# Perceiver block with cross-attention: the order of the key-side work written out per step, contexts split one batch later

**Profile.** How to read it: one execution, slowest core, us unless ns; L and a number is a source line. 1 busy time by engine, 2 the same in 40 slices (tenths; PEclk the granted TensorE clock), 3 DMA queues, 4 the chain that set the end, 5 groups by cost and what they waited for, 6 DMA issues and landing times. The chain is left out here.

```text
span 1631.9 us, 54151 instructions
## 1 busy us (share of the span) xinstructions
PE 1543.6 (95%) x23612; PEld 1145.6 (70%) x23612; DVE 1050.5 (64%) x2162; ACT 966.0 (59%) x1713; POOL 284.4 (17%) x229
## 2 busy tenths in 40 slices
PE   5989999999999999999999999999998689999997
PEld 3557777777776777777776767777666478888886
DVE  5476566666666666666666666666787656666651
ACT  3456666666666666666666666666655345455442
POOL 4441111112221111111122111111100201111100
PEclk9989999999999999999999999999999789999999
DMA  6434444444444444444444443444430200000000
GB/s 208 135 117 114 115 118 120 113 116 111 138 108 105 106 115 115 118 117 118 112 119 132 106 106 106 114 120 118 110 89 19 78 1 7 7 7 7 7 7 13
DMA packets 84251, 150.70 MB, mean 92 GB/s; under 512 B 41744, under 2 KB 50208, under 8 KB 84016
## 3 DMA queue, kind: packets, MB, share of 16 engines
q1 hardware_dynamic: 82896, 146.65, 33.9%
q10 hardware_dynamic: 1120, 0.59, 0.1%
HBM read 64.29 MB, written 4.19 MB: 42 GB/s over the span
## 5 line engine op out<-in xcount | busy, mean ns | idle before, releaser
L779 DVE TENSOR_REDUCE mx<-ring 128x1 f32<-128x512 f32 x768 | 487.7, 684 | 224.7 <-PE ring L934 224.4
L741 ACT ACTIVATE PR<-sc 128x512 f32<-128x512 f32 (+1 forms) x832 | 451.3, 598 | 77.8 <-PE sc L962 73.7
L962 PEld LDWEIGHTS sc<-QS,KS 128*128 128x128 f16 (+1 forms) x3328 | 216.9, 99 | 61.9 <-ACT PR L741 2.9
L962 PE MATMUL sc<-QS,KS 128*128 128x128 f16 (+1 forms) x3328 | 255.5, 220 | 2.4 <-ACT PR L741 1.5
L934 PE MATMUL ring<-KS,QS 96*128 96x512 f16 x768 | 251.5, 383 | 4.3 <-DVE mx L779 4.2
L978 PE MATMUL out_ps<-PR,V 128*32 128x64 f32 x13312 | 251.6, 221 | 3.2 <-issue 0.2
L198 DVE SCALAR_TENSOR_TENSOR Kl<-ring,bk_c,Kh 128x512 f16<-128x512 f32 x240 | 152.2, 634 | 155.8 <-ACT Kh L193 155.7
L978 PEld LDWEIGHTS out_ps<-PR,V 128*32 128x32 f32 x13312 | 205.0, 110 | 63.4 <-ACT PR L741 34.8
L205 ACT COPY V<-ring 128x512 f32<-128x512 f32 (+1 forms) x217 | 120.6, 556 | 194.5 <-PE ring L186 194.5
L193 ACT ACTIVATE Kh<-ring,bk_c 128x512 f16<-128x512 f32 x240 | 143.1, 596 | 150.6 <-PE ring L171 145.4
L678 POOL TENSOR_TENSOR split<-ctx_w,split 128x1024 f16<-128x1024 f32 (+1 forms) x60 | 102.8, 1713 | 436.6 <-ACT split L704 427.4
(11 more groups left out here) (206 smaller groups left out, 2129.3 us busy)
## 6 DMA issues: line engine op xcount, KB each, us to landing
ctx_w<-in_ctx_T SPq DMA_DIRECT2D x32, 1601.0 KB, 7.5
KS<-Kh SPq DMA_DIRECT2D x512, 100.1 KB, 2.2
KS<-Kl SPq DMA_DIRECT2D x256, 100.1 KB, 2.2
QS<-q_rows SPq DMA_DIRECT2D x192, 16.0 KB, 1.9
xN<-in_x SPq DMA_DIRECT2D x4, 512.0 KB, 10.5
out_dram<-res SPq DMA_DIRECT2D x8, 256.0 KB, 2.2
q_rows<-qh SPq DMA_DIRECT2D x2, 512.0 KB, 3.0
q_rows<-ql SPq DMA_DIRECT2D x2, 512.0 KB, 4.0
```

What stands on the lines that cost most here:

```text
L741: act.activation(PR[p_buf(b, t)][0:m, 512 * (j % 2):512 * (j % 2) + 512], sc[j % SC][0:m, :], ACT.Exp).then_inc(exped, 1)
L779: dve.tensor_reduce(mx[:, p, g:g + 1], bank[:, :], AX.X, ALU.max).then_inc(out_ring["B"], 1)
L962: last = pe.matmul(sc[j % SC][0:r, P * i:P * i + P], KS[b.par][:, p, P * t:P * t + r], QS[b.n % 3][:, p, :], start=True, stop=True)
```

**Old kernel.**

- time, median of 3 runs: 1634.34 us (1633.53 to 1636.67)
- the profiled execution's own time: 1633.72 us
- its span: 1631.9 us
- mean granted TensorE clock: 0.983 of full speed
- PE busy: 1543.6 us, 95% of the span
- DVE busy: 1050.5 us, 64%
- ACT busy: 966.0 us, 59%
- POOL busy: 284.4 us, 17%
- 400 to 500 us: PE, DVE, ACT busy: 98.89, 65.54, 66.81 us
- 400 to 500 us: granted clock, DMA share: 1.00, 0.42

**Task.**

```python
# x: (32, 64, 256), ctx: (32, 1601, 256), 16 heads of 16
def xattn(Q, ctx):                       # the part that the change touches
    q = split_heads(Q @ W_Q + b_Q)
    k = split_heads(ctx @ W_K + b_K)
    v = split_heads(ctx @ W_V + b_V)
    weights = softmax(einsum('bhqd,bhkd->bhqk', q, k) / sqrt(16), axis=-1)
    out = einsum('bhqk,bhkd->bhqd', weights, v)
    return merge_heads(out) @ W_O + b_O

x = x + xattn(layernorm(x), ctx)
x = x + rwkv(layernorm(x))               # time mix and channel mix, the tail
x = x + ternary_ffn(layernorm(x))        # ternary weights w_fc and w_proj, the tail
```

**Modification.** The spreading by cost is replaced by a written table. Each string of `STEPS` is one step, and `P` says where in the step the products stand (`AHEAD`). `DUE` keeps the products of two tiles in each odd step, and those of the last two tiles move into step 12, behind its uses. V's uses lie in steps 0 to 10 in place of 0 to 5, F moves from step 3 to step 12, M from step 11 to step 12.

The context of batch b+2 is split in steps 1 to 4 of batch step b; before, the context of b+3 was split in steps 5 to 8 of it. The load of w_proj waits for one split less and goes to another half of the buffer, the ternary work of w_proj is spread over two batch steps (29 and 30) in place of one, and the tail turns w_proj first and w_fc second.

```diff
-USES = key_side_order()
+STEPS = (
+    "V0", "V1 B00 B01 P", "B02 V2 B10 B11 B12", "P B20 B21 B22", "V3 B30 B31", "P B32 R0 B40", "V4 B41 B42",
+    "B50 P B51 B52", "K00 K01 V5 B60 B61", "P B62 B70 B71", "K02 V6", "B72 R1 P K03 K10", "M K11 K12 F K13 P")
+
+
+def read_steps():
+    uses, slots, ahead = [], [], []
+    for step in STEPS:
+        words = step.split()
+        ahead.append(words.index("P") if "P" in words else 0)
+        slots.append([])
+        for word in words:
+            if word != "P":
+                slots[-1].append(len(uses))
+                uses.append((word[0],) + tuple(int(d) for d in word[1:]))
+    return uses, slots, ahead
+
+
+USES, SLOTS, AHEAD = read_steps()
+DUE = {t: range(max(t - 2, 0), t) for t in range(1, KT, 2)}
+DUE[KT - 1] = range(KT - 2, KT)
...
-SLOTS = in_slots()
-
-FIRST_SPLITS = {0: 0, 1: 1, 2: 2, 3: 3}
-SPLITS = {5: 0, 6: 1, 7: 2, 8: 3}
-
-
-PREPARED = {(NB - 3, 0): [(1, 0)], (NB - 3, 1): [(1, 1), (1, 2)], (NB - 3, 2): [(1, 3)], (NB - 3, 4): [(1, 4)],
-            (NB - 3, 5): [(1, 5)], (NB - 3, 6): [(1, 6)], (NB - 3, 8): [(1, 7)], (NB - 3, 9): [(1, 8)],
-            (NB - 3, 10): [(1, 9)]}
+SPLITS = {1: 0, 2: 1, 3: 2, 4: 3}
+
+
+PREPARED = {(NB - 3, 0): [(1, 0)], (NB - 3, 1): [(1, 1), (1, 2)], (NB - 3, 4): [(1, 3)], (NB - 3, 6): [(1, 4)],
+            (NB - 3, 10): [(1, 5)],
+            (NB - 2, 0): [(1, 6)], (NB - 2, 4): [(1, 7)], (NB - 2, 6): [(1, 8)], (NB - 2, 8): [(1, 9)]}
...
-                sp.wait_ge(ctx_split, NB * NG)
+                sp.wait_ge(ctx_split, (NB - 1) * NG)
                 sp.dma_start(nat[1], w["w_proj"].rearrange("(r p) n -> p r n", p=P)).then_inc(nat_in[1], 16)
-                sp.dma_start(low_v, w["v"]).then_inc(low_in, 16)
...
                 load_rows(fixed(NB - 2))
+                sp.wait_ge(ctx_split, NB * NG)
+                sp.dma_start(low_v, w["v"]).then_inc(low_in, 16)
...
-                        if b.back == 0 and t in FIRST_SPLITS:
-                            split(r, FIRST_SPLITS[t])
-                        if b.n + 3 < NB and t in SPLITS:
-                            split(fixed(b.n + 3), SPLITS[t])
+                        if r is not None and t in SPLITS:
+                            split(r, SPLITS[t])
...
                         uses = SLOTS[t] if q is not None else []
-                        first = (len(uses) + 1) // 2
-                        for n in uses[:first]:
+                        for n in uses[:AHEAD[t]]:
                             key_use(q, r, n)
-                        if t % 2:
-                            for before in range(max(t - 2, 0), t):
-                                products(b, before)
+                        for before in DUE.get(t, ()):
+                            products(b, before)
                         if t == 2 and q is None:
                             spread_totals(prev, ring[3])
-                        for n in uses[first:]:
+                        for n in uses[AHEAD[t]:]:
                             key_use(q, r, n)
-                    for before in (KT - 2, KT - 1):
-                        products(b, before)
```

More of the change, by code:

```diff
@@ L52 @@
 SC = 3
[L55 to L74, removed]
-USES = key_side_order()
+STEPS = (
[15 more added lines that the diff above has]
+DUE[KT - 1] = range(KT - 2, KT)
 COUNT = {k: sum(u[0] == k for u in USES) for k in "KVBRMF"}
-COST = {"F": 0.1, "K": 1.28, "V": 1.3, "B": 0.45, "R": 0.4, "M": 0.3}
 def numbered(uses):
@@ L267, in perceiver_kernel @@
         natural = [split0[:, 0:NHC * D].rearrange("p (r n) -> p r n", n=D),
-                   ctx_w[:, third:third + NC * HID].rearrange("p (r n) -> p r n", n=HID)]
+                   ctx_w[:, 0:NC * HID].rearrange("p (r n) -> p r n", n=HID)]
         low = split0[0:16, NHC * D:NHC * D + HID + 17]
@@ L1289, in keep_turned @@
                     if b < 4:
-                        k, i = b // 2, b % 2
+                        act.copy(wfp[:, 2 * b:2 * b + 2, :], in_two(turning(b))).then_inc(w_kept, 1)
+                    else:
+                        k, i = (b - 4) // 2, b % 2
                         act.copy(wfc[:, k, 512 * i:512 * i + 512], turning(b)[:, :]).then_inc(w_kept, 1)
-                    else:
-                        h = 2 * (b - 4)
-                        act.copy(wfp[:, h:h + 2, :], in_two(turning(b))).then_inc(w_kept, 1)
                 def entry(s, g):
@@ L1672, in turn_weights @@
                     if b < 4:
-                        k, i = b // 2, b % 2
+                        for h in range(2):
+                            for o in range(NC):
+                                at = P * (2 * b + h)
+                                last = pe.transpose(bank[:, D * h + P * o:D * h + P * o + P],
+                                                    natural[1][:, o, at:at + P], ident[:])
+                    else:
+                        k, i = (b - 4) // 2, b % 2
                         pe.matmul(bank[:, :], low_v[:, P * k:P * k + P], mix[:, 512 * i:512 * i + 512],
@@ L1678, in turn_weights @@
                                              start=False, stop=(h == 3), skip_group_check=True)
[L1679 to L1684, removed]
                     last.then_inc(w_turned, 1)
```

**Effect.** Run time went down by 1.5%.

| | before | after |
|---|---|---|
| time, median | 1635.51 us (1633.53 to 1636.69) | 1611.13 us (1608.44 to 1612.47) |
| ratio of the times | | 0.985, 95% interval 0.9832 to 0.9868 |
| span of the profiled execution | 1631.9 us | 1610.3 us |
| one batch in the steady state | 37.36 us | 36.29 us |
| start of the last batch's last scores | 1258.08 us | 1227.31 us |

The change makes the kernel 1.5% faster.

A forecast was written before the change was run, and what follows sets the result against it. TensorE was taken to bound the attention. From 1635.51 us, 34.5 us in the loop and perhaps 3 in the last batches made 37 at best, less some 4 given back: 1601 us, 8 in 10 between 1592 and 1620.

The forecast's parts named there:

- The two waits: TensorE's recurring short waits inside an attention batch, in step 10 and at the batch's end; both should go, 1.15 us a batch.
- 0.51 us at the batch's end: Last products wait for the exponentials right behind the last scores: 1.61 us where the same 64 matmuls take 1.10.
- 0.64 us at the bunched maxima of step 10: In step 10 VectorE frees the ring late behind bunched maxima, so R and K start late: 0.17 + 0.47 us lost.
- F's finish at the batch's end: VectorE must finish F, evict once more and select before the next products, with only about 0.5 us to spare.
- the four maxima of step 2: Step 2 now has four maxima; part of the reason for giving back some 4 us of the gain.
- Splitting later costs nothing: The later context split ends several microseconds before the first K use in step 8, off TensorE's path; cost nothing.
- The last three batches: Ternary work holds up maxima in batch step 29, one wait 1.30 us; spreading it over two steps saves perhaps 3 us.
- 34.5 for the loop: Gain in the attention loop from removing both recurring waits: 1.15 us a batch over 30 batches.
- The 4 us set aside for new waits: Some 4 us given back for step 2's four maxima and VectorE's added work at the batch's end.

**Why the prediction came out right on the time, and which of its steps missed.**

The prediction was 1601 us with a range of 1592 to 1620, the measured time 1611.1. The main cause of the gain is the one forecast: TensorE bounds the attention, and the written order takes out its short waits inside a batch. A batch fell from 37.36 to 36.29 us, 1.06 us by the unrounded starts, 29.7 us over 28 batches. With only the old order written back into the table the batch took 37.56 us and the kernel 1646.7 us, so the batch's gain is the order's and nothing else's.

**The two waits went, and their sum held as a total, in part by luck.** The prediction read 0.51 us at the batch's end (64 products in 1.61 us where 1.10 do) and 0.64 us at the bunched maxima of step 10, 1.15 in all, and 1.06 came. In the changed kernel both are gone. Two terms were missing and nearly made up for each other. A wait of 0.11 us in step 4, behind the finish of F (the use with a finished batch's totals), went as well. M, the use that turns the maxima, had stood right ahead of the products of step 11 and overlapped with them; behind the last scores it costs 0.27 us more. The wait at the end is backed by a run: with the last products alone put right behind the last scores again the batch took 37.19 us, and its trace shows 0.59 us of waiting for exponentials and some 0.4 us for VectorE's selection.

**The split between causes did not hold.** Built up from the old order with the new split, late products alone gave 0.25 us (37.56 to 37.31), moving F behind them gave 0.66 (to 36.65), and spreading V and the maxima gave 0.36 (to 36.29). The later split took 0.20 back. These parts depend on one another. Most of F's 0.66 undoes what the later split had done to F in step 3: the waits in step 4 were 0.11 us before, and 0.57 to 0.72 with the new split. Taken out of the changed kernel, late products are worth 0.90, and F's place 3.5, of which some 1.1 are the clock's.

**F was booked on the wrong side.** The prediction counted F's finish at the batch's end as a burden on VectorE and set aside some 4 us for that and for the four maxima of step 2. Neither cost anything that shows: through a whole batch of the steady state TensorE's starts show no wait at a maximum or at a selection. With the new split the order needs F away from step 3. With F alone put back there the kernel took 1707.0 us, 4.4% more than the kernel before the change. VectorE's finish of F ran beside GpSimd's split, one of its multiplications took 1.99 us in the median in place of 0.29, and TensorE stood for 2.1 to 2.4 us at the ring. In 19 of 28 batches the granted clock then fell too, to 0.96 over the batch, and these took 40.0 to 40.5 us, against 38.5 to 38.9 at the full clock. What F would cost in step 3 of the new order with the split elsewhere was not run.

**"Splitting later costs nothing" was wrong.** The step asked only whether the split is ready for the first K use. It did not ask what runs beside it. GpSimd's subtractions of about 2 us moved from steps 5 to 8 into steps 1 to 4, where F's finish stood. With the old order and the new split the multiplication in that finish took 0.82 us in the median over 26 batches where it takes 0.29, and the batch 0.20 us more.

**The tail was not priced at all; this is the step that kept 9 us of the gain.** The diff swapped the order in which the tail turns its two weight matrices, and the prediction passed over it. From the last scores to the end it went from 373.8 to 383.0 us. With w_fc first again and all else as changed it is 373.0 us, and the kernel takes 1601.9 us. VectorE's wait for the first exponentials grew from 2.1 to 6.7 us and that for nT from 0.43 to 5.8, since ScalarE has to copy pieces of w_fc ahead of each, and TensorE needs 2.14 us for such a piece at the full clock and 4.0 at half. Before, those pieces were turned while VectorE was at a layernorm and TensorE had nothing else to do: TensorE was busy for 10.00 of 10 us from 1268 and again from 1278; after, for 7.24 and 7.79 in the two stretches that answer to them. The clock takes part: over the first 73.6 us behind the last scores the mean granted clock was 0.77 before, 0.70 in the changed kernel and 0.77 again with w_fc first. How much of the 9.2 us is the clock and how much the queue behind ScalarE was not separated.

**The last three batches** were to save 3 us by spreading the ternary work. From the start of batch step 29 to the last scores it was 87.77 us before and 87.20 after, a gain of 0.57. Step 29, from its start to that of step 30, fell from 40.99 us (1170.31 to 1211.30) to 39.14 (1140.11 to 1179.25). Step 30 rose from 30.41 (to 1241.71) to 30.59 (to 1209.84), and step 31 up to its last scores from 16.37 to 17.47. TensorE's listed waits there did not go, they only moved: 6.1 us before, 7.1 after, the longest 1.3 and 2.0.

The numbers together: 0.5 up to the second batch, 29.7 in 28 batches and 0.6 in the last three, less 9.2 in the tail, are the 21.6 us by which the span fell. The forecast's 34.5 for the loop was 4.8 too high, half of it as it counted 30 batches where 28 gained steadily, half as each gained 1.06 and not 1.15; its 3 for the last batches was 2.4 too high; and it had no term for the tail. The 4 us set aside for new waits, which did not come, brought the sum closer than its reasons deserved. That the time with the tail's old order, 1601.9 us, is nearly the 1601 forecast is luck of this kind.

**What to carry to other kernels.**

Where one engine bounds a loop and seems 99% busy, its starts, laid beside the pace of each kind of instruction, show the waits that an order can win. Here their sum, 1.15 us, came within a tenth of the 1.06 gained, though two smaller terms were missing and the split among causes was wrong. When work moves in time, price every engine that it will newly run beside, and above all short SBUF work of VectorE that lies on the way to freeing a buffer. Read the whole diff for the ends too: an order swapped once, outside the loop, can cost a third of what the loop gains.

**What the runs showed of the hardware that was not expected.**

A multiplication of two SBUF tensors on VectorE (128x128, float32) does not slow down in proportion when it starts during a GpSimd tensor_tensor: it ends just behind it. In three kernels GpSimd's instruction ended at 548.25, 535.67 and 507.57 us and VectorE's at 548.39, 535.82 and 507.71. It was 0.14 to 0.16 us later in each of the 75 batches between 150 and 1130 us in which the multiplication began behind GpSimd's start, whether 1.4, 0.29 or 0.16 us behind. Alone it takes 0.29 us. In the median it took 0.82 us over 26 batches with the old order and the new split, and 1.99 over 24 batches with F alone put back. In the one batch of F put back where the multiplication began just before GpSimd's subtraction (at 772.74), it took 0.29 us, and the two instructions behind it took 2.04 in place of 0.42:

```profile
772.73 0.29 DVE L814 TENSOR_TENSOR o_sel<-o_sel,s_sel 128x128 f32<-128x128 f32 x1
773.06 2.04 DVE L817 TENSOR_SCALAR combT<-o_sel,bv_c 128x64 f32<-128x64 f32 x2
```

VectorE's maxima, which read PSUM, keep their 0.68 us beside the same subtractions. The Trainium skill, in "GPSIMD Engine Reference", section 8 (Key points), says that GpSimd shares its SBUF interfaces with VectorE and that they contend where VectorE's instruction has two SBUF inputs; the traces agree, and the price here was the rest of GpSimd's instruction.

A wait in a busy loop can cost more than itself. With F alone put back into step 3, TensorE was busy for 38.02 of the 40.43 us of the batch from 482.66 us; it stood 2.4 us at the ring, the granted clock then fell to 0.50 for a time, 0.96 over the batch, and the 64 products behind the wait took 1.94 us in place of 1.10. Waits of the same kind in 9 of 28 batches left it at 1.00.

In the tail's start the granted clock falls where TensorE has run short of work, in the kernel before as in the changed one; how far it then reaches into the turning of the weights depends on their order. Two stretches of 10 us in the tail's start of the changed kernel (windows: length, busy time of each engine, granted clock, DMA):

```profile
1257.00:1267.00 10.00, 6.26 (x26) 3.45 (x25) 3.95 (x9) 5.80 (x7) 0.00 (x0) 0.89 0.00 0
1267.00:1277.00 10.00, 6.95 (x20) 4.06 (x18) 3.81 (x9) 4.16 (x7) 0.00 (x0) 0.50 0.00 0
```

The second of them is at 0.50, the lower level of 1.2 GHz, with 6.95 us of TensorE busy in it, most of that the turning of w_fc at half speed. By the Trainium skill, "TensorE: Matmul & The Clock Gate", Part 1, the throttled state is the default and activity lifts it; the traces agree in that the changed kernel's attention, with TensorE busy all the time, runs at 1.00 from 400 to 800 us.
